# Linear attention's roots move from GpSimd to ScalarE and VectorE; the mixer's weights change queue; the embedding's turn changes place

**Profile.** One profiled execution on the slowest core, in us unless ns is written; L12 is line 12 of the kernel. 1 busy time (PEld: TensorE's weight loads), 2 busy tenths in 40 slices (PEclk: granted clock), 3 DMA queues, 4 the chain that ended last, 5 costly groups with the idle time before them and its releaser, 6 DMA issues. The chain is left out here.

```text
span 1960.4 us, 27457 instructions
## 1 busy us (share of the span) xinstructions
PE 1593.1 (81%) x7934; PEld 978.5 (50%) x7935; DVE 1289.3 (66%) x2532; ACT 919.4 (47%) x1697; POOL 592.5 (30%) x636
## 2 busy tenths in 40 slices
PE   5869899999997799999975796899983589852980
PEld 3432233333333455666654453799971466651760
DVE  3658778888883158888886698466654577645332
ACT  3543667777775266666652218233321344412430
POOL 5430000000000113333222000666637777201736
PEclk9986999999998899999986898899995899975985
DMA  3442411212211000000000500455563233112785
GB/s 104 153 144 63 139 51 54 66 54 62 59 41 32 1 1 1 22 22 22 22 33 32 236 1 1 138 168 169 170 137 116 83 100 100 33 63 56 187 139 178
DMA packets 103667, 159.47 MB, mean 81 GB/s; under 512 B 17485, under 2 KB 82125, under 8 KB 102861
## 3 DMA queue, kind: packets, MB, share of 16 engines
q1 hardware_dynamic: 84366, 105.77, 16.3%
q0 software_dynamic: 19200, 52.45, 11.3%
HBM read 101.15 MB, written 56.62 MB: 80 GB/s over the span
## 5 line engine op out<-in xcount | busy, mean ns | idle before, releaser
L637 DVE TENSOR_REDUCE arena<-ps 128x1 f32<-128x512 f32 x512 | 322.3, 683 | 75.8 <-PE ps L438 72.7
L596 ACT ACTIVATE arena<-ps 128x512 f32<-128x512 f32 x512 | 293.6, 598 | 113.9 <-PE ps L464 107.4
L1543 POOL DMA_INDIRECT arena<-z_dram,arena x208 | 200.3, 963 | 239.1 <-DVEq L93 137.2
L438 PE MATMUL ps<-arena 96*128 96x512 bf16 x512 | 189.4, 401 | 22.3 <-DMA arena<-split_dram 17.1
L464 PE MATMUL ps<-arena 99*128 99x512 bf16 x512 | 196.3, 388 | 8.5 <-DMA arena<-arena 8.3
L1884 POOL DMA_INDIRECT arena<-y_dram,arena x128 | 130.4, 1019 | 42.9 <-issue 35.7
L1794 PE MATMUL ps<-arena 128*128 128x128 f32 x1152 | 141.9, 276 | 0.0
L474 PE MATMUL ps<-arena 128*32 128x512 f32 x1024 | 138.2, 612 | 0.7 <-ACT arena L596 0.3
L1794 PEld LDWEIGHTS ps<-arena 128*128 128x128 f32 x1152 | 136.0, 193 | 0.1
L1011 PE MATMUL ps<-arena 128*128 128x256 f32 x512 | 115.5, 384 | 12.6 <-ACT arena L1108 12.6
L1560 ACT ACTIVATE arena<-ps 128x512 f32<-128x512 f32 x104 | 62.3, 599 | 126.3 <-PE ps L1553 126.2
(11 more groups left out here) (260 smaller groups left out, 3129.6 us busy)
## 6 DMA issues: line engine op xcount, KB each, us to landing
y_dram<-arena SPq DMA_DIRECT2D x104, 256.0 KB, 2.3
arena<-split_dram SPq DMA_DIRECT2D x384, 64.0 KB, 2.3
split_dram<-arena SPq DMA_DIRECT2D x8, 1536.0 KB, 5.4
z_dram<-arena SPq DMA_DIRECT2D x16, 512.0 KB, 3.0
zT_dram<-arena SPq DMA_DIRECT2D x8, 512.0 KB, 2.6
arena<-zT_dram SPq DMA_DIRECT2D x8, 512.0 KB, 7.4
arena<-in_w_gu SPq DMA_DIRECT2D x1, 4096.0 KB, 19.7
out<-arena SPq DMA_DIRECT2D x16, 256.0 KB, 2.5
```

The source lines that it names most:

```text
L438: pe.matmul(ps[:, i % 3, :], q6[0:SROWS, r, h, qt * P:(qt + 1) * P], k6[0:SROWS, r, h, :], start=True, stop=True).then_inc(s1_done, 1)
L596: act.activation(pT[:, kt % 2, h, :], ps[:, 3 + (g * 16 + c) % 3, :], ACT.Exp).then_inc(exp_done, 1)
L637: dve.tensor_reduce(nmax[:, qt, h:h + 1], ps[:, i % 3, :], AX.X, ALU.max, negate=True).then_inc(max_done, 1)
L1543: pool.indirect_dma_start(out=self.x[:, s, n, :], out_offset=None, in_=self.source, in_offset=bass.IndirectOffsetOnAxis(ap=self.d.tokens[: ...
```

**Timings so far.**

| what | value |
|---|---|
| median of 3 runs | 1958.84 us (1956.38 to 1959.88) |
| profiled execution's own time | 1962.27 us |
| its span | 1960.4 us |
| TensorE, matmuls | 1593.1 us (81%) |
| TensorE, weight loads | 978.5 us (50%) |
| VectorE | 1289.3 us (66%) |
| ScalarE | 919.4 us (47%) |
| GpSimd | 592.5 us (30%) |
| mean granted TensorE clock | 0.906 |

**Reference program.**

```python
x = emb[tokens] + pos_enc(S, D)
q, k, v = split(x @ in_proj_w.T + in_proj_b)
attn = softmax(q @ k.T / sqrt(16))             # 16 heads
h = layer_norm(layer_norm(x + attn_out) + ff)  # transformer block
h = h + rwkv_mixer(_layernorm(h))
h = h + moe_16_experts_top_4(_layernorm(h))
# linear attention, on z = (h - mean) / sqrt(var + 1e-5)
q, k, v = split(z @ W_qkv)
q, k = relu(rmsnorm(q, qn_w)), relu(rmsnorm(k, kn_w))   # eps 1e-6
h = h + (q @ (k.T @ v) / (q @ k_sum + 1e-6)) @ W_out + b_out
h = h + moe_32_experts_top_1(_layernorm(h))
```

**Modification.** In linear attention GpSimd keeps only the gathers. Each root becomes a ScalarE square root with the epsilon as bias, followed by a VectorE reciprocal; the power on GpSimd is gone. The mixer's weights are issued by ScalarE, one tensor in each of the eight groups of the second pair of batches, and ScalarE waits for them at the stage's end. In the embedding, the turn of the next batch comes after all four projections, and ScalarE's copy of it after the fourth part.

```diff
@@ embedding, ScalarE and TensorE
-                    if m == 2 and not last:
-                        keep_turned(b + 1, 1 - s, b * 2)
                     act.activation(parts[:, s, m, 0, :], ...).then_inc(part0, 1)
+                    if m == 3 and not last:
+                        keep_turned(b + 1, 1 - s, b * 2)
                     act.wait_ge(rest0, b * 4 + m + 1)
...
                 for m in range(4):
-                    if m == 3 and not last:
-                        turn(b + 1, 1 - s)
...
+                if not last:
+                    turn(b + 1, 1 - s)
@@ attention, SyncE and ScalarE
             step(0, True)
-            load_mixer_weights()
...
+            def load_mixer_weight(u):
+                dst, name = (...)[u]
+                act.dma_start(dst, ...).then_inc(mixer_in, 16)
...
+                        if c == 8 and pair == 1:
+                            load_mixer_weight(u)
@@ the norm's class
             def dve_norm(self, dve, b, s, wait_slot):
                 wait_slot()
-                dve.wait_ge(self.rstd_steps, b * 2 + 2)
+                dve.wait_ge(self.rooted, b + 1)
+                dve.reciprocal(self.rstd[:, s], self.rstd[:, s]).then_inc(self.rstd_steps, 1)
+                dve.wait_ge(self.rstd_steps, b + 1)
...
+            def act_root(self, act, b, s, eps):
+                act.wait_ge(self.stat_steps, b * 2 + 2)
+                act.activation(self.rstd[:, s], self.mv[:, s, :, 1], ACT.Sqrt, bias=eps).then_inc(self.rooted, 1)
@@ linear attention, GpSimd
             def step(b, s, ahead, behind):
                 if ahead >= 3:
                     fetch_index(pool, b + 3, 1 - s)
-                    fetch_rows(pool, 1 - s, 0, 1)
-                if behind >= 1:
-                    f10.pool(pool, b - 1, 1 - s)
-                if ahead >= 3:
-                    fetch_rows(pool, 1 - s, 1, 3)
-                if ahead >= 1:
-                    mean_squares(b + 1, 1 - s)
-                if ahead >= 3:
-                    fetch_rows(pool, 1 - s, 3, K5)
-                if ahead >= 2:
-                    f9.pool(pool, b + 2, s)
+                    fetch_rows(pool, 1 - s, 0, K5)
@@ linear attention, ScalarE
+            def root_mean_squares(n, s):
+                act.wait_ge(squared, n * TT * 2 + TT * 2)
+                act.activation(ssq[:, s], ssq[:, s], ACT.Sqrt, bias=eps_rms, scale=1.0 / D).then_inc(rms_steps, 1)
...
+                if behind >= 1:
+                    f10.act_root(act, b - 1, 1 - s, eps_norm)
+                if ahead >= 1:
                     keep(b + 1, 1 - s, (0, 1))
...
                     keep(b + 1, 1 - s, (2, 3))
+                    root_mean_squares(b + 1, 1 - s)
                 act.wait_ge(att_turned, b + 1)
                 act.activation(attT9, ps[:, 4:6, :], ACT.Copy).then_inc(attT_ready, 1)
+                if ahead >= 2:
+                    f9.act_root(act, b + 2, s, eps_norm)
                 if ahead >= 1:
                     relu(b + 1, 1 - s)
@@ linear attention, VectorE
             def scale(n, s):
-                dve.wait_ge(rms_steps, n * 2 + 2)
+                dve.wait_ge(rms_steps, n + 1)
+                dve.reciprocal(ssq[:, s], ssq[:, s]).then_inc(rms_inverted, 1)
+                dve.wait_ge(rms_inverted, n + 1)
```

More of the change, by code:

```diff
@@ L381, in sp_attn @@
             sp.dma_start(W_O, a["w_o"]).then_inc(wo_in, 16)
[L383 to L386, removed]
             def load(g, u, b):
@@ L410, in sp_attn @@
             step(0, True)
-            load_mixer_weights()
             with sp.Fori(1, B // 2) as pair:
                 step(pair, False)
-            sp.wait_ge(mixer_in, 16 * 8)
             for g in range(GROUPS - 3, GROUPS):
@@ L604, in keep_tile @@
                 act.activation(contextT, ps[:, 7, 256:512], ACT.Copy).then_inc(tile_ready, 1)
+            def load_mixer_weight(u):
+                dst, name = ((norms.rearrange("p n d -> p (n d)"), "norms"), (turned_norm, "turned_norm"), (b_1, "b_1"), (W_1, "w_1"), (W_2, "w_2"),
+                             (vecs, "vecs"), (W_KVR, "w_kvr"), (W_WO, "w_wo"))[u]
+                act.dma_start(dst, a[name].to_broadcast((P, 5 * D)) if u == 0 else a[name]).then_inc(mixer_in, 16)
             act.sem_inc(exp_done, 1)
@@ L625, in act_attn @@
             keep_context(GROUPS - 1)
+            act.wait_ge(mixer_in, 16 * 8)
             for t in range(TT):
@@ L718, in __init__ @@
                 self.scaled = sem(name + "_scaled")
+                self.rooted = sem(name + "_rooted")
                 self.turned = sem(name + "_turned")
@@ L769, in act @@
                 act.activation(self.zT[:, s, :, self.pad:], ps[:, 0:KC, :], ACT.Copy).then_inc(self.zT_ready, 1)
[L771 to L777, removed]
         free[0] = PERSIST
@@ L1923, in build @@
         head_of = take(HH)
-        mhalf8 = take(2 * TT).rearrange("p (t n) -> p t n", n=2)
+        eps_norm, eps_rms = take(1), take(1)
+        rms_inverted = sem("rms_inverted")
         f9 = Front("lin")
@@ L1983, in pool_linear @@
         def pool_linear(pool):
-            pool.memset(mhalf8, -0.5).then_inc(ones9, 1)
+            pool.memset(eps_norm, LN_EPS).then_inc(ones9, 1)
+            pool.memset(eps_rms, 1e-6).then_inc(ones9, 1)
             pool.memset(onesb, 1.0).then_inc(ones9, 1)
             pool.memset(v9[:, :, :, :, P:P + 1].rearrange("p s t c m -> p (s t c) m"), 1.0).then_inc(ones9, 1)
[L1988 to L1993, removed]
             def step(b, s, ahead, behind):
@@ L1997, in step @@
                     fetch_index(pool, b + 3, 1 - s)
-                    fetch_rows(pool, 1 - s, 0, 1)
-                if behind >= 1:
-                    f10.pool(pool, b - 1, 1 - s)
-                if ahead >= 3:
-                    fetch_rows(pool, 1 - s, 1, 3)
-                if ahead >= 1:
-                    mean_squares(b + 1, 1 - s)
-                if ahead >= 3:
-                    fetch_rows(pool, 1 - s, 3, K5)
-                if ahead >= 2:
-                    f9.pool(pool, b + 2, s)
[L2009 to L2020, removed]
+                    fetch_rows(pool, 1 - s, 0, K5)
+            for b in range(3):
+                fetch_index(pool, b, b % 2)
+                fetch_rows(pool, b % 2, 0, K5)
             trailed(pool, step)
-            f10.pool(pool, B - 1, 1)
         def pe_linear(pe):
@@ L2118, in pe_linear @@
             pe.wait_ge(w10_in, 32)
-            pe.wait_ge(ones9, 3)
+            pe.wait_ge(ones9, 4)
             for t in range(TT):
@@ L2160, in step @@
                     keep(b + 1, 1 - s, (2, 3))
+                    root_mean_squares(b + 1, 1 - s)
                 act.wait_ge(att_turned, b + 1)
                 act.activation(attT9, ps[:, 4:6, :], ACT.Copy).then_inc(attT_ready, 1)
+                if ahead >= 2:
+                    f9.act_root(act, b + 2, s, eps_norm)
                 if ahead >= 1:
                     relu(b + 1, 1 - s)
-            act.wait_ge(ones9, 3)
+            act.wait_ge(ones9, 4)
+            f9.act_root(act, 0, 0, eps_norm)
             f9.act(act, 0, 0, lambda: None)
             keep(0, 0, range(TT), first=True)
+            root_mean_squares(0, 0)
+            f9.act_root(act, 1, 1, eps_norm)
             relu(0, 0)
             trailed(act, step)
+            f10.act_root(act, B - 1, 1, eps_norm)
             f10.act(act, B - 1, 1, lambda: act.wait_ge(lg10_done, B - 2))
```

**After the run.** Change in run time: -2.3%.

The kernel with the change takes 1915.08 us (median of 4 runs, 1913.77 to 1918.04), against 1959.36 us before in the same runs: a ratio of 0.9774, 95% interval 0.9759 to 0.9788, or 44.3 us less. The two profiled executions lie a little further apart than the medians: spans of 1960.4 and 1911.6 us, 48.8 us.

What follows compares the result with a forecast made beforehand. Linear attention, with its roots on GpSimd behind the gathers, was taken to bound most of the kernel. Opening 10, steps 10, last root 1, attention 7 and embedding 2 summed to 30 us, so 1929 us, between 1915 and 1946.

Steps and rivals of the forecast that it cites:

- The last root: Linear attention's last inverse root, moved from GpSimd to ScalarE and VectorE: claimed to give 1 us.
- The opening of linear attention: Linear attention before its repeated steps: first roots no longer stand behind gathers in GpSimd's order, about 10 us earlier.
- The steps: Linear attention's seven step boundaries: shorter root waits before scaling q and k, 1.5 us each, 10 us in all.
- The two norms' roots: Linear attention, repeated step: VectorE's 2.28 us wait before the front norm becomes mostly hidden behind the k-v matmuls.
- Attention: Attention stage: TensorE's 8.3 us wait for the rows of maxima nearly goes once the mixer's weights are spread, 7 us.
- The embedding: Embedding: the turned copy fills ScalarE's 0.76 us wait, TensorE then waits for it; 0 to 0.5 us a batch, 2 in all.
- The way to a slower kernel: ScalarE's table switches around each of 24 roots, two 1.3 us loads each, about 45 us; 1975 us, slower 0.05.

**Why the prediction was right, and where its terms were too small.**

The main cause is the inverse root of the mean squares of q and k in linear attention. On GpSimd it took 2.19 us from the last sum of squares to VectorE's scaling; on ScalarE and VectorE it takes 0.61 us. That stretch lies on the chain that sets every step from one batch to the next, since the relu, TensorE's next transposes and all that follows wait for the scaling. With this root alone put back on GpSimd, linear attention took 285.8 us, against 258.8 us with the whole change and 290.3 us before: 27.0 of the 31.5 us that the stage gained. The kernel then took 1937.7 us, against 1915.1 us with the change and 1957.9 us before, run beside it. The 27.0 us are no share of a sum: with the roots of the two norms alone put back on GpSimd the stage lost 13.0 us, and both hold up the same first step.

- **The outcome.** Forecast were 1929 us within 1915 to 1946 us, and faster with a chance of 0.91. Measured were 1915.08 us, at the very edge of the range: 44.3 us less, where 30 were counted. The direction and the place held, but the time lies inside the range by 0.08 us, and that is luck. The last root's 1 us came out; the four other terms were too small, the one for the steps most.
- **The opening of linear attention, 10 us.** It was forecast that the first roots, freed from the gathers ahead of them in GpSimd's order, bring the first step forward by 10 us. It came 11.5 us earlier (63.8 to 52.3 us from the stage's start). With the mean squares' root alone back on GpSimd the opening was 8.2 us longer than with the whole change; with the norms' roots alone back, 7.7 us.
- **The steps, 1.5 us each and 10 us in all: the term that was mis-sized most.** Seven steps, from the first batch's transposes of q to the last batch's, gained 17.4 us. The wait that was priced has the right size (2.19 less 0.61 is 1.58 us), though it was no queue behind gathers: in the step that was read GpSimd took up the root 0.20 us after the last sum, and the rest is its two instructions and their signals. Three things were left out. A repeated step also lost about 0.5 us in which TensorE had waited for the front norm: 26.93 us became 24.87 us. The step that was read, one of 26.93 us, was taken for all of them, while the first two took 30.4 and 28.3 us; in the first the root did stand behind gathers, and VectorE waited 5.80 us for it. And TensorE's idle 2.4 us before its transposes sometimes cost its clock as well: with the mean squares' root put back, transposes after that gap took 1.97 us in three of the last six steps and 1.09 us in the others, and those steps 28.0 us instead of 26.45 us. With the change the gap is 0.49 us, and the transposes behind it stay at 1.09 us. The Trainium skill ("TensorE: Matmul & The Clock Gate", section "What's actually happening") has it that the throttled clock is the default and activity releases it; the three steps at 1.97 us agree, at a granted clock of 0.50, while the three at 1.09 us kept the full clock over the same gap. Of the 17.4 us the clock is a small part in the profiled pair: the third to seventh steps before ran at a granted clock of 1.00, the first began at half clock before and after, and the second alone had slow transposes behind a wait for this root, for some 1.5 us (an estimate: 28.0 less 26.45). For other executions it stays open: a run with this root back and the gap filled with spare matmuls kept every repeated step's transposes at full clock, but overran the gap by 0.9 us and gained nothing.
- **GpSimd's room was not in the sum.** The prediction named GpSimd's order only as a cause of late roots. With the new roots in place and GpSimd still doing its old, now unread work, linear attention took 269.5 us: 10.7 us of the gain were lost, 6.3 of them in the steps, where the gathers came late from the third on. So the shorter wait pays in full only because GpSimd was relieved too. In the kernel before, VectorE's waits for gathers were no longer than after the change (23.5 and 25.6 us in the stage), so late gathers were not yet the limit there.
- **The two norms' roots.** It was forecast that VectorE's 2.28 us wait before the front norm shrinks and then hides behind the k-v matmuls. It vanished. With the mean squares' root off GpSimd it costs nothing in a repeated step: with the norms' roots alone back there the repeated steps still took 24.87 us, and the 13.0 us that this cost lay in the opening and in the second step, where the front norm's root stood behind sixteen gathers.
- **The last root, 1 us.** It gave that: the last norm starts 0.69 us after its moments are ready, where it was 1.69 us. From the last step's start to the stage's end it got 2.6 us shorter; the other 1.6 us are TensorE's clock, as the transposes and the sixteen matmuls behind them took 1.73 and 3.01 us before and 1.09 and 1.95 us after.
- **Attention, 7 us.** The cause was named rightly: the mixer's weights held up the rows of maxima. The stage gained 10.4 us. TensorE's wait was 8.3 us, and the matmuls behind it ran at half clock for 4.6 us (0.63 us instead of 0.38 us), which was not counted: some 2 us, an estimate from the mean granted clock of 0.53 there. With the weights spread over eight groups but left in SyncE's queue, the stage took 471.5 us, against 471.7 us on ScalarE's queue: it was the burst and not the queue.
- **The embedding, 2 us.** The mechanism holds: the copy now fills ScalarE's wait of 0.76 us, and the batch read took 13.0 us (48.57 to 61.53) instead of 13.8 us (51.73 to 65.50). The stage gained 4.1 us in the profiled pair, where 2 were counted; other executions with the same embedding start attention at 134.3 to 136.6 us, against 139.0 us in the one profiled execution before, so 2.5 to 4.7 us.
- **The way to a slower kernel.** Two table loads around every root would have cost some 45 us. There was one load in the stage, of 1.28 us.

**What to carry to other kernels.**

Look for the small instruction on the chain that runs on a slow engine: eight numbers a partition took 1.67 us there and 0.5 us on two other engines, and the chain that sets a 27 us step waited for them. When a wait falls, ask which engine is nearly full behind it, since it sets the next step (here GpSimd's old work, kept up, took back 6.3 us of the steps' 17.4). And price an idle TensorE at more than its length where it sometimes comes back at half clock.

**What the runs showed of the hardware that had not been expected.**

- A gap of 2.4 us before TensorE's transposes was followed by half clock in some steps and not in others of the same execution (1.97 and 1.09 us for the same eight transposes), so one step of a trace is no measure for all.
- 3.8 MB of weights in eight transfers cost 10.4 us when issued together ahead of small transfers, and nothing that shows when issued one in each group, in the same queue or in another (471.5 and 471.7 us for the stage).
